# Quantised rows transposed by DMA instead of TensorE, in a layer of linear attention and an int8-style feed-forward block

### Which function is being tuned?

```python
# attention: projection with a low-rank part per batch row, then linear attention over 32 positions
q, k, v = split((x @ W_base.T + lora(x)) @ W_qkv.T)
q, k = elu(q) + 1, elu(k) + 1
out = q * cumsum(k * v) / (q * cumsum(k) + 1e-9)
x = x + out @ W_out.T * 0.25
# feed-forward, both operands quantised per row
def qdq(v):                                   # per row of v
    scale = maximum(max(abs(v)) / 127, 1e-8)
    return clip(round(v / scale), -127, 127) * scale
y = x @ W2.T + lora2(x)
gate, up = split(qdq(y) @ qdq(w_gate_up).T)   # 2 x 704 columns
h = silu(gate) * up
x = x + qdq(h) @ qdq(w_down).T
```

### Which lines change?

- `y`: VectorE subtracts `MAGIC` in two operations for a chunk (`y_whole`, two tiles of 128 x 256 each, fp32 in, bf16 out), and SyncE's queue issues one DMA transpose for each tile (`y_transpose`). The eight transposes on TensorE and the copy out of PSUM (`yqT_job`, `yqT_copy`) go, for all 8 chunks.
- The hidden rows: ScalarE quantises them, for all chunks; GpSimd no longer does. For chunks 0 to 5 ScalarE then subtracts `MAGIC` (`hid_whole`) and a DMA transpose of 128 x 768 bf16 follows (`hid_transpose`). The last two chunks keep the transposes on TensorE and `hid_copy`.
- Adding one to `q` on GpSimd is written as times one plus one.
- SyncE's loads, transposes and stores stand in one written-out list, and the lists of TensorE, VectorE, ScalarE and GpSimd are put in another order, in the start-up, the step and the finish.

```diff
+        yw = sb("yw", [P, TT, D], BF16)
+        hw = [sb(f"hw{i}", [P, FP], BF16) for i in range(2)]
...
+        PE_ROWS = (NCH - 2) * TT
+        def by_dma(i):
+            return i < PE_ROWS
...
+            def y_transpose(m, b, t):
+                sp.wait_ge(s_yw, 2 * m + t // 2 + 1)
+                wait(sp, gu_ps, TT * (m - 2) + t + 1)
+                sp.dma_start_transpose(yqT[b][:, :, t * P:(t + 1) * P], yw[:, t, :]).then_inc(yT_in[t], 16)
+
+            def hid_transpose(m, j):
+                i = m * TT + j
+                sp.wait_ge(s_hw, i + 1)
+                wait(sp, dn_ps, i - 1)
+                sp.dma_start_transpose(hqT[j % 2][:], hw[j % 2][:]).then_inc(hT_in[j % 2], 16)
...
-            def yqT_job(n, b):
...
             def gate_up(m, b, j):
                 i = m * TT + j
+                pe.wait_ge(yT_in[j], 16 * (m + 1))
                 if j == 0:
-                    pe.wait_ge(s_yqT, m + 1)
...
             def down(m, j):
                 i = m * TT + j
-                pe.wait_ge(s_hqT, i + 1)
+                if by_dma(i):
+                    pe.wait_ge(hT_in[j % 2], 16 * (i // 2 + 1))
+                else:
+                    pe.wait_ge(s_hqT, i - PE_ROWS + 1)
...
+            def hid_quantise(m, j):
+                act.wait_ge(s_hquant, 2 * m + j // 2 + 1)
+                i = m * TT + j
+                if by_dma(i - 2):
+                    wait(act, s_hw, i - 1)
+                else:
+                    act.wait_ge(hT_ps, i - 1 - PE_ROWS)
+                quantise(hq[j % 2][:, 0:F], gu[:, j, F:F2], hquant[:, j:j + 1]).then_inc(s_hq, 1)
+
+            def hid_whole(m, j):
+                i = m * TT + j
+                act.wait_ge(s_hq, i + 1)
+                wait(act, hT_in[j % 2], 16 * (i // 2))
+                nc.scalar.activation(hw[j % 2][:, 0:F], hq[j % 2][:, 0:F], ACT.Identity,
+                                     bias=unmagic[:]).then_inc(s_hw, 1)
...
             def phi_q(n, k):
                 pool.wait_ge(s_qelu, 2 * n + k + 1)
-                nc.gpsimd.tensor_scalar(qphi[:, k, :], qphi[:, k, :], 1.0, None, ALU.add).then_inc(s_qphi, 1)
+                nc.gpsimd.tensor_scalar(qphi[:, k, :], qphi[:, k, :], 1.0, 1.0, ALU.mult, ALU.add).then_inc(s_qphi, 1)
...
-            def hid_quantise(m, j):
-                pool.wait_ge(s_hquant, 2 * m + j // 2 + 1)
-                wait(pool, hT_ps, m * TT + j - 1)
-                nc.gpsimd.tensor_scalar(hq[j % 2][:, 0:F], gu[:, j, F:F2], hquant[:, j:j + 1], MAGIC, ALU.mult,
-                                        ALU.add).then_inc(s_hq, 1)
...
-            def yqT_copy(n, b):
-                dve.wait_ge(tail_ps, tail_done(n, "yqT"))
-                wait(dve, gu_ps, TT * (n - 1))
-                V.tensor_scalar(yqT[b][:].rearrange("p k c -> p (k c)"), tail_bank(n, "yqT").bitcast(F16),
-                                HALF_BIAS, None, ALU.subtract).then_inc(s_yqT, 1)
+            def y_whole(n, g):
+                dve.wait_ge(s_yq, 4 * n + 2 * g + 2)
+                for t in (2 * g, 2 * g + 1):
+                    wait(dve, yT_in[t], 16 * n)
+                V.tensor_scalar(yw[:, 2 * g:2 * g + 2, :], yq[:, 2 * g:2 * g + 2, :], MAGIC, None,
+                                ALU.subtract).then_inc(s_yw, 1)
```

More of the change, by code:

```diff
@@ L227, in adaln_attn_ffn_kernel @@
         s_x1f, s_x1hi, s_zaf, s_split = sem("s_x1f"), sem("s_x1hi"), sem("s_zaf"), sem("s_split")
-        s_ystat, s_yq, s_yqT, s_x1k = sem("s_ystat"), sem("s_yq"), sem("s_yqT"), sem("s_x1k")
+        s_ystat, s_yq, s_yw, s_x1k = sem("s_ystat"), sem("s_yq"), sem("s_yw"), sem("s_x1k")
+        yT_in, hT_in = [sem(f"yT_in{t}") for t in range(TT)], [sem(f"hT_in{i}") for i in range(2)]
+        s_hw = sem("s_hw")
         gu_ps, hT_ps, dn_ps = sem("gu_ps"), sem("hT_ps"), sem("dn_ps")
@@ L324, in step @@
[L324 to L332, removed]
+                sp.dma_start(out_v[m * TT + j], fin[j][:]).then_inc(stored[j], 16)
+            def y_transpose(m, b, t):
+                sp.wait_ge(s_yw, 2 * m + t // 2 + 1)
+                wait(sp, gu_ps, TT * (m - 2) + t + 1)
+                sp.dma_start_transpose(yqT[b][:, :, t * P:(t + 1) * P], yw[:, t, :]).then_inc(yT_in[t], 16)
@@ new lines, in hid_transpose, with start_up @@
+            def hid_transpose(m, j):
[3 more added lines that the diff above has]
+                sp.dma_start_transpose(hqT[j % 2][:], hw[j % 2][:]).then_inc(hT_in[j % 2], 16)
+            def start_up():
+                load_x(1, 1)
+                load_x(2, 0)
+                load_x(4, 0)
+                load_x(3, 1)
+                y_transpose(0, 0, 0)
+                y_transpose(0, 0, 1)
+                y_transpose(0, 0, 2)
+                y_transpose(0, 0, 3)
+                y_transpose(1, 1, 0)
+                hid_transpose(0, 0)
+                y_transpose(1, 1, 1)
+                y_transpose(1, 1, 3)
+                y_transpose(1, 1, 2)
+                hid_transpose(0, 1)
+                hid_transpose(0, 2)
+                hid_transpose(0, 3)
+                hid_transpose(1, 0)
+                y_transpose(2, 0, 0)
+                hid_transpose(1, 1)
+                store(0, 0)
+                y_transpose(2, 0, 2)
+                y_transpose(2, 0, 1)
+                store(0, 2)
+                load_x(5, 1)
+                store(0, 3)
+                y_transpose(2, 0, 3)
+                hid_transpose(1, 2)
+                store(0, 1)
+                load_x(6, 0)
+                hid_transpose(1, 3)
+                store(1, 1)
+                y_transpose(3, 1, 0)
+                hid_transpose(2, 0)
+                hid_transpose(2, 1)
+                store(1, 3)
+                store(1, 2)
+                store(1, 0)
+                y_transpose(3, 1, 1)
+                y_transpose(3, 1, 2)
+                hid_transpose(2, 2)
+                y_transpose(3, 1, 3)
+                load_x(7, 1)
+                hid_transpose(2, 3)
+                store(2, 0)
+                y_transpose(4, 0, 0)
+                y_transpose(4, 0, 1)
+                hid_transpose(3, 0)
+                hid_transpose(3, 1)
+                store(2, 3)
+                store(2, 1)
+                hid_transpose(3, 2)
+                y_transpose(4, 0, 2)
+                y_transpose(4, 0, 3)
+                hid_transpose(3, 3)
+                y_transpose(5, 1, 0)
+                store(2, 2)
+                hid_transpose(4, 0)
+                hid_transpose(4, 1)
+                y_transpose(5, 1, 1)
+                store(3, 3)
+                y_transpose(5, 1, 2)
+                store(3, 0)
+                store(3, 1)
+                y_transpose(5, 1, 3)
+                hid_transpose(4, 3)
+                hid_transpose(4, 2)
+                store(3, 2)
+                hid_transpose(5, 0)
+                y_transpose(6, 0, 0)
+                hid_transpose(5, 1)
+                store(4, 1)
+                y_transpose(6, 0, 1)
+                y_transpose(6, 0, 2)
+                store(4, 0)
+                store(4, 2)
+                y_transpose(6, 0, 3)
+                store(4, 3)
+                hid_transpose(5, 2)
+                hid_transpose(5, 3)
+                store(5, 2)
+                store(5, 0)
+                y_transpose(7, 1, 0)
+                y_transpose(7, 1, 1)
+                y_transpose(7, 1, 2)
+                store(5, 1)
+                y_transpose(7, 1, 3)
+                store(6, 0)
+                store(5, 3)
+                store(6, 2)
+                store(6, 1)
+                store(6, 3)
+                store(7, 1)
+                store(7, 0)
+                store(7, 2)
+                store(7, 3)
@@ L333, in _ @@
+            start_up()
             for j in range(TT):
@@ L1207, in finish @@
+                hid_whole(NCH - 4, 0)
+                hid_whole(NCH - 4, 1)
+                z_high(NCH - 1)
+                y_quantise(NCH - 3, 1, 1)
+                nc.scalar.preload_act_table_set("natural_log_exp_and_others")
+                exp_of(NCH - 1, 1, "k0")
+                first_inverse(NCH - 2, 1)
+                exp_of(NCH - 1, 1, "q0")
+                x1k_copy(NCH - 3, 1, 0)
+                hid_factor(NCH - 4, 1)
                 nc.scalar.preload_act_table_set("silu_and_others")
@@ L1426, in step @@
                 x1_low(c[1], 0)
+                phi_q(c[0], 0)
+                x1_low(c[1], 1)
                 hidden(c[2], 2)
+                hidden(c[2], 3)
+                product(c[0], 0, den, ksum)
+                residual(c[3], p[3], 1)
+                product(c[0], 0, num, kvsum)
                 hid_scale(c[2], p[2], 0)
-                x1_low(c[1], 1)
-                residual(c[3], p[3], 1)
-                hid_quantise(c[2], 0)
-                phi_q(c[0], 0)
-                hidden(c[2], 3)
+                phi_q(c[0], 1)
@@ L1461, in finish @@
[L1461 to L1469 removed]
+                x1_low(NCH - 3, 1)
```

(19 more changed lines are left out.)

819 lines of the change are left out of this document (383 added, 436 removed).

### What does the profiler show before the change?

One profiled execution on the slowest core, in us unless ns is written; L12 is line 12 of the kernel. 1 busy time (PEld: TensorE's weight loads), 2 busy tenths in 40 slices (PEclk: granted clock), 3 DMA queues, 4 the chain that ended last, 5 costly groups with the idle time before them and its releaser, 6 DMA issues. The chain is left out here.

```text
span 329.6 us, 5060 instructions
## 1 busy us (share of the span) xinstructions
PE 299.3 (91%) x1696; PEld 215.6 (65%) x1696; DVE 271.4 (82%) x391; ACT 216.4 (66%) x357; POOL 247.4 (75%) x216
## 2 busy tenths in 40 slices
PE   4999889999998989999998999999999988789764
PEld 3867666675686658755885578666877676457342
DVE  2487977886989887978999789998999899876852
ACT  1534565677778966578868776797758574754732
POOL 1029758645896896987977987859795899995893
PEclk9999999999999999999999999999999999999969
DMA  8951200200000000030120000200000000001012
GB/s 250 337 150 38 65 2 0 65 0 2 1 0 2 16 1 18 16 98 1 34 80 1 18 16 22 76 1 16 18 33 0 18 0 32 18 1 66 17 38 75
DMA packets 16137, 13.49 MB, mean 41 GB/s; under 512 B 3760, under 2 KB 15856, under 8 KB 16112
## 3 DMA queue, kind: packets, MB, share of 16 engines
q1 hardware_dynamic: 15504, 12.59, 12.1%
q10 hardware_dynamic: 608, 0.59, 0.5%
HBM read 8.98 MB, written 4.19 MB: 40 GB/s over the span
## 5 line engine op out<-in xcount | busy, mean ns | idle before, releaser
L1320 POOL TENSOR_TENSOR shared<-shared 128x704 f32<-128x704 f32 x32 | 56.9, 1786 | 6.3 <-ACT shared L1018 6.3
L1780 DVE TENSOR_TENSOR shared<-sw_b,ps_gu 128x1408 f32<-128x1408 f32 x30 | 48.4, 1615 | 7.2 <-PE ps_gu L340 7.0
L340 PE MATMUL ps_front<-xT_hi,Wc_hi 128*128 128x512 f32 x96 | 44.6, 464 | 0.9 <-DVE kphi L1698 0.9
L340 PE MATMUL ps_gu<-W1T,shared 128*128 128x512 bf16 x180 | 40.7, 362 | 2.0 <-DVE shared L1780 1.2
L340 PE MATMUL ps_front<-xT_lo,Wc_hi 128*128 128x512 f32 x96 | 37.9, 395 | 0.0
L340 PE MATMUL ps_front<-xT_hi,Wc_lo 128*128 128x512 f32 x96 | 37.8, 394 | 0.0
L1311 POOL TENSOR_TENSOR attn<-rcp,num 128x512 f32<-128x512 f32 x16 | 22.4, 1402 | 19.8 <-DVE rcp L1731 19.8
L1304 POOL TENSOR_TENSOR num<-qphi,kvsum 128x512 f32<-128x512 f32 x16 | 25.0, 1559 | 14.7 <-DVE kvsum L1720 14.7
L1018 ACT ACTIVATE shared<-shared,ymax 128x704 f32<-128x704 f32 x32 | 28.0, 880 | 10.8 <-DVE shared L1780 10.4
L1031 ACT ACTIVATE shared<-ps_hT,unbias 128x768 bf16<-128x768 f16 x32 | 28.5, 890 | 7.4 <-PE ps_hT L637 7.3
L1339 POOL TENSOR_TENSOR shared<-shared 128x256 f32<-128x256 f32 x32 | 26.6, 831 | 7.5 <-DVE shared L1807 7.4
(11 more groups left out here) (197 smaller groups left out, 796.0 us busy)
## 6 DMA issues: line engine op xcount, KB each, us to landing
out_dram<-shared SPq DMA_DIRECT2D x32, 128.0 KB, 1.7
x_in<-in_x_dram SPq DMA_DIRECT2D x7, 512.0 KB, 3.9
shared<-in_L_ffn_w_gate_up_dram SPq DMA_DIRECT2D x1, 1408.0 KB, 9.7
shared<-in_L_attn_W_qkv_dram SPq DMA_DIRECT2D x3, 256.0 KB, 5.1
shared<-in_L_ffn_w_down_dram SPq DMA_DIRECT2D x1, 704.0 KB, 11.0
x_in<-in_x_dram ACTq DMA_DIRECT2D x1, 512.0 KB, 5.0
shared<-in_L_cond_Wt_dram SPq DMA_DIRECT2D x1, 256.0 KB, 3.6
shared<-in_L_cond_W_base_dram SPq DMA_DIRECT2D x1, 256.0 KB, 5.4
```

Source lines behind the costliest of these rows:

```text
L340: return nc.tensor.matmul(o, lhsT, rhs, start=start, stop=stop)
L1320: nc.gpsimd.tensor_tensor(gu[:, j, F:F2], gu[:, j, F:F2], gu[:, j, 0:F], ALU.mult).then_inc(s_hid, 1)
L1780: V.tensor_tensor(gu[:, j, :], sw_b[:], gu_bank(m, j)[:, 0:F2], ALU.mult).then_inc(s_gu, 1)
```

### How fast was the old version?

| | |
|---|---|
| time, median of 3 runs | 334.35 us (332.69 to 335.03) |
| the profiled execution | 332.44 us |
| its span in the profile | 329.6 us |
| TensorE (PE) busy | 299.3 us, 91% |
| VectorE (DVE) busy | 271.4 us, 82% |
| GpSimd (POOL) busy | 247.4 us, 75% |
| ScalarE (ACT) busy | 216.4 us, 66% |
| granted TensorE clock, mean | 0.99 of full speed |
| DMA queue of SyncE | 12.59 MB, 12.1% of the 16 DMA engines' time |

### Faster or slower?

Change in run time: -4.0%.

After the change the kernel takes 320.75 us (319.70 to 321.89, 4 runs) against 334.48 us before (332.69 to 335.03, 4 runs): 13.7 us less, ratio 0.960 with the 95% interval 0.955 to 0.965. The profiled execution took 319.7 us, with a span of 317.9 us.

The account below looks back on a forecast made before the run. TensorE set the pace before; VectorE, at 31.1 us a chunk, was to become the limit. About 8 us from the steady part plus 3 from start-up and finish, less 1 for the last y, gave -10 to -11 us: 323.5 us, range 312 to 336.

Parts of the forecast that it names:

- 17 us of transposes: TensorE, whole kernel: transposes of hidden rows and y removed from the pace-setting engine, 2.6 us a chunk, 17 us in all.
- Four quantisations a chunk less and adding one at about 0.7 us instead of 1.70: GpSimd: four quantisations of 1.0 us fewer and a cheaper adding of one, 6 us a chunk less.
- an engine with room: GpSimd in a steady chunk of 34 us: busy for 22.4 us, against VectorE's 31.1.
- 0.6 us more a chunk: VectorE: one operation of 0.69 us becomes two of 0.6 each; at 31.1 us a chunk it becomes the limit.
- 3.5 us more a chunk: ScalarE: gains four quantisations, about 3.5 us a chunk; the subtraction costs what the 0.89 us copy did.
- 2 to 4 us each and covered: DMA transposes: 2 to 4 us each, covered because the order gives the hidden rows most of a step.
- The rival: SyncE's queue: transposes of 8 us or more make TensorE wait, 350 us or more; slower by over 1% given 0.17.
- 8 us were expected from the steady part: Steady part: about 1.5 us a chunk gained over five and a half chunks, 8 us.
- 3 from start-up and finish: Start-up and finish: GpSimd's quantising and adding one stand in chains there, some 3 us gained.
- 1 back for the last chunk: Last chunk: its y pays about 1 us for the DMA.
- a chunk at 34 us: Steady part before the change: about 34 us a chunk, four gate-and-up tiles of the 20 in 170 us.
- The 1.5 us a chunk: Steady part: gain expected of TensorE's 2.6 us a chunk, since VectorE becomes the limit.

### Why was the prediction right, and where its argument was not?

Predicted were 323.5 us, with 312 to 336; measured were 320.75 us, 13.7 less than before. The direction and the size were right. The sum was put together almost as it came; the reason for which it was expected holds in half.

The main cause is the relief of TensorE and of GpSimd in lists that are placed anew for it. In the steady part, the five chunks from 1 to 5, the time fell by 9.3 us (176.4 to 167.1), and TensorE's busy time by 9.1 (168.7 to 159.6). That the new lists need the relief is shown. With TensorE's transposes given back as idle work (15.7 us) the kernel takes 329.4 us, 8.5 more than after (6.1 of it in the five chunks). With GpSimd's old load given back (42 us in the trace) it takes 344.9 us, 23 more and slower than before the change. That the relief needs the new lists is shown only in part. In the old lists, TensorE with 100 transposes fewer takes 333.7 us and GpSimd's multiply-add alone 334.4 us, against 334.5. Both, with most of GpSimd's quantising left out as well, take 332.6 us, or 3.7 us less in the five chunks of the fastest execution. A reduction of VectorE's cut in half (10 us) gives 2.1 us, and nothing in the five chunks. None of these kernels has the whole relief: the transposes took only 4 us off TensorE's busy time in the five chunks, about half of what the change did, and the detour of `y` through PSUM stayed. The costs of giving back were measured one at a time and need not add up (8.5 and 23 are more than the 13.7 gained), so the 13.7 us are not divided here between engines and order.

- **TensorE.** The prediction took 17 us of transposes off the engine that sets the pace. The groups of the transposes fell by 17.8 us, from 21.8 to 4.0. The engine's busy time fell by less, 16.1 us, from 299.3 to 283.2, in a trace that lacks 14 of its products, so rather 13 us: in the five chunks 1.8 us a chunk, or 1.5 by the same estimate, and not 2.6. Operations of TensorE overlap their neighbours (the groups of before add up to 447 us, with the engine busy for 299.3), and the prediction added up the groups. That this time lay on the path as it stood was wrong too: in the old order TensorE was busy for 96% of the steady part, and yet with fewer transposes most of its freed time turned into idle time, 11.0 us in five chunks instead of 7.7. That the job that it waited for next came no sooner is the likely reason, and not shown job by job.
- **GpSimd.** Four quantisations a chunk less and adding one at about 0.7 us instead of 1.70, 6 us a chunk: adding one took 0.75, and a chunk of the steady part has 5.7 us less. What was undersized is its weight. The prediction had it as an engine with room, worth something only in the start-up and the finish; with nothing but the single addition put back, 14 us, the new kernel takes 326.4 us, 5.3 more, and 3.0 of that lie in the five chunks.
- **VectorE.** Expected were 0.6 us more a chunk, which would make it the limit and eat half of TensorE's gain. This step failed. Its busy time fell by 11 us, from 271.4 to 260.4. The two subtractions took 0.47 us each on average, not 0.6, and its operations with two inputs in SBUF got shorter: the scans 1.41 and 1.36 us before, 1.28 and 1.22 after, the subtraction behind the masked low-rank product 0.97 before and 0.69 after. Fewer of GpSimd's two-input operations fell beside them: the two lie side by side for 17.7 us of the scans before and 8.8 after. The lighter GpSimd alone does not do that, so it is put down to the new places: with 30 us of GpSimd's work left out in the old order the scans kept 1.38 and 1.41 us. In the new order VectorE's time counts: with 0.35 us of idle writes behind each scan, 5.6 us in all, four chunks took 139.7 us instead of 135.1.
- **ScalarE.** 3.5 us more a chunk were expected; it was 3.9 in the five chunks. It is at 45 of 50 us in the steady part now.
- **The DMA transposes.** Expected at 2 to 4 us each and covered. They took 2.3 and 2.8 us, and TensorE's products waited 3.8 us for them in the whole kernel. The rival, 8 us or more each in one queue, did not come up. "VectorE: DVE Perf Modes" of the Trainium skill, in its section on the three transpose paths, gives 1.3 us for one block of 128 x 128. No run here transposes a single block; two took 2.3 us and six 2.8 us, so the time does not grow with the number of blocks as that figure times the number would. Covering them is the order's doing, as far as one run tells: with the jobs in the old order and the transposes by DMA the kernel takes 379.6 us, and TensorE waits 22.4 us for rows of `y`. How the rows were placed in that run, and its lower granted clock (0.92), have their shares in this number.
- **The stages.** 8 us were expected from the steady part, 3 from start-up and finish, and 1 back for the last chunk. The five chunks took 9.3 us less, the finish 3.2 less, and the start-up 0.8 more. A part of the 3.2 us may be the granted clock, which in the kernel before fell to 0.51 and 0.64 for 8 us near the end, with TensorE busy for 6.6 of them, and after the change was full up to the last 2 us. The prediction also had a chunk at 34 us, from 20 tiles in 170 us; from chunk to chunk it was 35.3, and 33.4 after.

So the nearness of the number is partly luck. The 1.5 us a chunk were what was left until VectorE would become the limit, at 31.1 us a chunk. It did not become it (30.7 us of a chunk of 33.4 after, where TensorE has at least 31.9); TensorE's own smaller saving came with 1.9 us a chunk, and two errors, 2.6 us instead of 1.8 and a limit that did not come, met near the middle.

Not tried was the new order with TensorE's own transposes and GpSimd's own quantising in it, nor other placings of the new jobs in the old order; so the best time of either order without the other stays open.

### What carries over to other kernels?

When every engine has a fixed list, and the fullest is 90% busy or more, expect most of the relief of one engine to show up as idle time until the lists are placed anew: price it by the engine's load only if the order changes with it. The opposite test, idle work in the finished kernel, tells what an engine's time is worth there, at the place where the idle work stands. See which of GpSimd's two-input operations begin just before VectorE's operations with two SBUF inputs: placing them apart shortened VectorE's work here, and a faster GpSimd alone did not. Cover a DMA that replaces a short step of TensorE with other TensorE jobs, about 3 us of them. Before adding up small operations of TensorE, check how much of them overlaps their neighbours. And compare stages at the same granted clock before a few microseconds are put down to a change.

### What did the runs show of the hardware that was not expected?

- On GpSimd a `tensor_scalar` of 128 x 512 fp32 with one operation (plus one) took 1.67 us, and with two (times one, plus one) 0.75 us. With the single operation put back into the new kernel it took 1.62 us again.
- A subtraction of VectorE with two SBUF inputs took 1.76 us when a two-input operation of GpSimd had begun just before it, and 0.69 us alone. It also took 0.69 us when it began 0.04 us before such an operation, which then took 1.80 us instead of 1.40. An operation of VectorE that reads PSUM and one SBUF operand did not change (1.59 to 1.62 us).
- The single addition on GpSimd, slow as it is, mostly did not lengthen the scans that lay beside it: in the kernel before seven scans with 0.5 to 1.1 us of it beside them took 1.21 or 1.22 us, as long as with nothing beside; two others took 1.33 and 1.48.
- A DMA transpose within SBUF costs mostly a fixed time: 2.3 us for two blocks of 128 x 128 bf16, 2.8 us for six.
- Leaving out 100 of 192 transposes of 128 x 128 fp16 on TensorE took 5.6 us off their group (16.9 to 11.3) and 3.3 us off the engine's busy time, where 0.08 us each, the mean of the group, would give 8.3.
